# Attention scores computed for two heads at a time, inside the next head's projection

## The diff under test

`scores` now takes a pair of heads j (heads 2j and 2j + 1), waits until both have been evicted, and writes both into one PSUM bank, 256 columns each; bank 4 and bank 5 alternate by pairs. It is called from within `proj`, ahead of output tile 1 of head 2j + 2; the last pair comes behind the last projection. `s_sc` still counts heads, and `s_sev` now counts pairs. VectorE's `score_out` copies the 512 columns of a pair by one instruction, behind the squares of head 2j + 2. The hardware loops start one pair later.

```diff
--- before.py
+++ after.py
@@ -456,11 +456,13 @@
                           tile_position=(0, 32 * q))
             last.then_inc(s_mlp, 1)
 
-            def proj(h, i, s, first):
+            def proj(h, i, s, first, before=None):
 
 
                 pe.wait_ge(s_split, h * PIECES + i + 1)
                 for m in range(4):
+                    if m == 1 and before is not None:
+                        scores(h, *before)
                     if not first:
                         pe.wait_ge(s_pev, h * PROJ + 4 * i + m - 3)
                     elif m < 2:
@@ -473,17 +475,20 @@
                                       start=kt == 0 and j == 0, stop=kt == KT - 1 and j == 2)
                     last.then_inc(s_proj, 1)
 
-            def scores(h, i, s, first):
-
-                pe.wait_ge(s_pev, h * PROJ + 4 * i + 4)
+            def scores(h, j, first, bank=None):
+
+                bank = S0 + (j % 2 if bank is None else bank)
+                pe.wait_ge(s_pev, h * PROJ + 8 * j + 8)
                 if not first:
-                    pe.wait_ge(s_sev, h * HEADS + i - 1)
-                for g in range(HG):
-                    for q in range(QUADS):
-                        r = slice(g * P + 32 * q, g * P + 32 * q + 32)
-                        last = mm(ps[32 * q:32 * q + 32, S0 + s, g * SEQ:(g + 1) * SEQ], qk[0][s][:, r],
-                                  qk[1][s][:, r], start=True, stop=True, tile_position=(0, 32 * q))
-                last.then_inc(s_sc, 1)
+                    pe.wait_ge(s_sev, h * PAIRS + j - 1)
+                for s in range(2):
+                    for g in range(HG):
+                        for q in range(QUADS):
+                            r = slice(g * P + 32 * q, g * P + 32 * q + 32)
+                            at = slice((s * HG + g) * SEQ, (s * HG + g + 1) * SEQ)
+                            last = mm(ps[32 * q:32 * q + 32, bank, at], qk[0][s][:, r],
+                                      qk[1][s][:, r], start=True, stop=True, tile_position=(0, 32 * q))
+                    last.then_inc(s_sc, 1)
 
             for h in range(HALVES):
 
@@ -519,21 +524,21 @@
                     pe.wait_ge(s_ol, h * UNITS)
                 proj(h, 0, 0, True)
                 proj(h, 1, 1, False)
-                scores(h, 0, 0, True)
-                proj(h, 2, 0, False)
-                scores(h, 1, 1, True)
-                with pe.Fori(0, HEADS // 4 - 1) as i:
-                    for n in range(2, 6):
-                        proj(h, 4 * i + n + 1, (n + 1) % 2, False)
-                        scores(h, 4 * i + n, n % 2, False)
+                for j in range(2):
+                    proj(h, 2 * j + 2, 0, False, (j, True, j))
+                    proj(h, 2 * j + 3, 1, False)
+                with pe.Fori(1, HEADS // 4 - 1) as i:
+                    for j in range(2):
+                        proj(h, 4 * i + 2 * j + 2, 0, False, (2 * i + j, False, j))
+                        proj(h, 4 * i + 2 * j + 3, 1, False)
+                proj(h, HEADS - 2, 0, False, (PAIRS - 2, False, 0))
                 proj(h, HEADS - 1, 1, False)
-                scores(h, HEADS - 2, 0, False)
-                scores(h, HEADS - 1, 1, False)
+                scores(h, PAIRS - 1, False, 1)
 
 
                 pe.wait_ge(s_acc, h * PROJ + PROJ)
                 for c in range(CHUNKS):
-                    pe.wait_ge(s_sev, h * HEADS + HEADS - 1 + c)
+                    pe.wait_ge(s_sev, h * PAIRS + PAIRS - 1 + c)
                     mm(ps[:, S0 + c, :], ones[:], acc[:, 1, c * CHUNK:(c + 1) * CHUNK], start=True, stop=True)
                 for g in range(HG):
                     last = mm(ps[:, 3, g:g + 1], acc[:, 0, g * P:(g + 1) * P], ones[:, 0:1], start=True, stop=True)
@@ -857,20 +862,22 @@
                             dve.wait_ge(s_acc, h * PROJ + 4 * n + m - 3)
                             tt(a, a, sq[m][:], ALU.add).then_inc(s_acc, 1)
 
-                def score_out(n, s):
-                    dve.wait_ge(s_sc, h * HEADS + n + 1)
-                    ts(sc[:, bass.ds(n * HG * SEQ, HG * SEQ)], ps[:, S0 + s, 0:HG * SEQ], 1.0, None, ALU.mult
+                def score_out(j, bank):
+                    dve.wait_ge(s_sc, h * HEADS + 2 * j + 2)
+                    ts(sc[:, bass.ds(j * 2 * HG * SEQ, 2 * HG * SEQ)], ps[:, S0 + bank, :], 1.0, None, ALU.mult
                        ).then_inc(s_sev, 1)
 
                 squares(0, True)
-                with dve.Fori(0, HEADS // 2 - 1) as i:
-                    squares(2 * i + 1, False)
-                    score_out(2 * i, 0)
-                    squares(2 * i + 2, False)
-                    score_out(2 * i + 1, 1)
+                squares(1, False)
+                with dve.Fori(0, HEADS // 4 - 1) as i:
+                    for j in range(2):
+                        squares(4 * i + 2 * j + 2, False)
+                        score_out(2 * i + j, j)
+                        squares(4 * i + 2 * j + 3, False)
+                squares(HEADS - 2, False)
+                score_out(PAIRS - 2, 0)
                 squares(HEADS - 1, False)
-                score_out(HEADS - 2, 0)
-                score_out(HEADS - 1, 1)
+                score_out(PAIRS - 1, 1)
 
 
                 dve.wait_ge(s_tot, h + 1)
```

## The program it belongs to

```python
q = hidden_states @ Wq + bq            # 2048 rows x 512 -> 2048 x 4096
k = hidden_states @ Wk + bk
v = hidden_states @ Wv + bv
q = rms_norm(q, gq)                    # over all 4096 columns
k = rms_norm(k, gk)
...                                    # 32 heads of 128, 64 sequences of 32
attn = jnp.einsum('bhqd,bhkd->bhqk', q, k) * scale
attn = jax.nn.softmax(attn, axis=-1)
out = jnp.einsum('bhqk,bhkd->bhqd', attn, v)
return out @ Wo + bo
```

## Baseline

| | |
|---|---|
| median of the three runs | 1761.19 us |
| the three runs | 1757.29, 1761.19, 1762.19 us |
| span of the profiled execution | 1760.7 us |
| TensorE busy in the span | 1692.5 us, 96% |
| VectorE, ScalarE, GpSimd busy | 920.4, 628.4, 621.4 us |
| projection phases with scores (57 to 419 us and 857 to 1235 us): TensorE busy | 358.74 of 362 us and 374.83 of 378 us |
| granted TensorE clock in both | 1.00 |
| the chain of work that ended last: line 472 (projections), line 484 (scores) | 40%, 2% |

### Profiler output for the unedited kernel

The page is one execution under the profiler, slowest core; times in us unless marked ns, Lnnn a source line. Parts: engine busy times, 40 slices in busy tenths (PEclk is TensorE's granted clock), DMA queues, the critical chain, the costliest instruction groups (busy, mean ns, idle before and its releaser), DMA issues.

```text
span 1760.7 us, 32542 instructions
## 1 busy us (share of the span) xinstructions
PE 1692.5 (96%) x11973; PEld 1357.5 (77%) x11980; DVE 920.4 (52%) x1632; ACT 628.4 (36%) x1356; POOL 621.4 (35%) x296
## 2 busy tenths in 40 slices
PE   5999999998999999999999999999899999999966
PEld 5888888887888888888888888887788888888611
DVE  6432332336666676666432232224766676676566
ACT  3444444443323223223444444444223323223311
POOL 3433433447322443322233433445343342242012
PEclk8999999999999999999999999999999999999988
DMA  3111111112111111102211111112111110110798
GB/s 125 39 47 48 45 39 48 48 36 84 28 33 36 48 48 36 48 13 72 85 48 48 44 39 48 48 36 72 37 49 37 48 36 26 45 48 1 181 222 224
DMA packets 37062, 102.99 MB, mean 58 GB/s; under 512 B 3728, under 2 KB 3856, under 8 KB 37008
## 3 DMA queue, kind: packets, MB, share of 16 engines
q1 hardware_dynamic: 36720, 101.20, 20.1%
q0 software_dynamic: 144, 0.79, 0.1%
q10 hardware_dynamic: 144, 0.26, 0.1%
HBM read 93.85 MB, written 8.39 MB: 58 GB/s over the span
## 4 chain that ended last, share of the span: by engine, by line
PE 91%; DVE 4%; DMA 2%; SPq 2%; issue 1%; ACT 1%; ACTq 0%; DVEq 0%
PE ps L472 40%; PE ps L585 20%; PE ps L554 19%; PE ps L569 6%; PE ps L484 2%; DMA xim<-x_scratch 2%; SPq L307 1%; PE ps L600 1%; PE ps L510 1%; DVE bdb L818 0%; DVE sma L900 0%; SPq L315 0%; DVE mean L881 0%; PE ps L537 0%; DVE sma L910 0%
## 5 line engine op out<-in xcount | busy, mean ns | idle before, releaser
L472 PE MATMUL ps<-hTh,wv 128*128 128x512 f32 x2048 | 637.7, 393 | 4.3 <-issue 4.0
L858 DVE TENSOR_TENSOR acc<-acc,sq 128x512 f32<-128x512 f32 x248 | 211.8, 854 | 498.7 <-ACT qT L679 264.4
L472 PEld LDWEIGHTS ps<-hTh,wv 128*128 128x128 f32 x2048 | 379.6, 188 | 84.8 <-issue 6.2
L472 PE MATMUL ps<-hTl,wv 128*128 128x512 f32 x1024 | 398.9, 390 | 0.0
L554 PE MATMUL ps<-wv,hTh 128*128 128x512 f32 x1024 | 362.0, 397 | 5.3 <-ACT vt L708 5.3
L360 POOL TENSOR_TENSOR wv<-raw,ones 128x1024 fp32r<-128x1024 f32 x96 | 183.4, 1910 | 486.6 <-PE ps L472 471.3
L722 ACT ACTIVATE oh<-ps,bvp 128x128 fp32r<-128x128 f32 x512 | 159.7, 363 | 500.9 <-PE ps L569 500.9
L675 ACT ACTIVATE sq<-ps,hcur 128x512 f32<-128x512 f32 x256 | 176.5, 689 | 416.1 <-PE ps L472 410.0
L940 DVE SCALAR_TENSOR_TENSOR ol<-ps,cst,oh 128x128 fp32r<-128x128 f32 x512 | 155.8, 346 | 237.1 <-ACT oh L722 236.0
L363 POOL TENSOR_TENSOR wv<-raw,wv 128x1024 fp32r<-128x1024 f32 x96 | 255.3, 2659 | 7.5
L360 POOL TENSOR_TENSOR woh<-raw,ones 128x1024 fp32r<-128x1024 f32 x32 | 62.4, 1950 | 508.3 <-PE ps L585 508.3
(11 more groups left out here) (104 smaller groups left out, 1324.7 us busy)
## 6 DMA issues: line engine op xcount, KB each, us to landing
raw<-wqk SPq DMA_DIRECT2D x64, 512.0 KB, 3.6
raw<-wvo SPq DMA_DIRECT2D x64, 512.0 KB, 3.6
xim<-x_scratch SPq DMA_DIRECT2D x64, 256.0 KB, 14.1
sc<-x SPq DMA_DIRECT2D x2, 2048.0 KB, 10.0
xg<-x_scratch SPq DMA_DIRECT2D x16, 256.0 KB, 14.5
out<-zo SPq DMA_DIRECT2D x16, 256.0 KB, 13.3
x_scratch<-yacc SPq DMA_DIRECT2D x1, 2048.0 KB, 8.4
x_scratch<-yacc SPq DMA_DIRECT2D x2, 1024.0 KB, 9.1
```

The source lines that it names most:

```text
L472: last = mm(ps[:, m, :], a[s][:, w], b[:, kt, c * CHUNK:(c + 1) * CHUNK], start=kt == 0 and j == 0, stop=kt == KT - 1 and j == 2)
L858: tt(a, a, sq[m][:], ALU.add).then_inc(s_acc, 1)
```

## Forecast, written ahead of the run

TensorE was taken to bound both projection phases. Per half, 15 x 0.38 = 5.7 us saved less 0.35 us in the tail gave 5.35 us net, 10.7 us in all: forecast 1750.5 us, range 1747 to 1756.

## Measured

Run time went down by 0.88%.

The changed kernel takes 1745.4 us (median of 4 runs, 1743.46 to 1746.21); beside it the kernel before took 1760.33 us (4 runs, 1757.29 to 1762.19). The ratio is 0.9912, with a 95% interval of 0.9898 to 0.9926: 13 to 18 us faster. The forecast was 1750.5 us, with a range of 1747 to 1756: the gain is larger than the range allowed.

The account below looks back on a forecast made before the run.

Parts of the forecast that it names:

- the feared wait of TensorE before every pair: Projection phases: lagging evictions stall TensorE half a microsecond before each of 30 double blocks, 15 us, 1765.5 us; slower: 0.03.

## Afterwards

### Why the prediction had the right direction and too small a gain

The measured main cause: the changed kernel goes half as often from projection matmuls to score matmuls and back, and each passage there and back costs TensorE, which bounds the kernel in these phases, about 0.4 us. The "phases" are the two stretches, one in each half of the rows, from the first to the last projection matmul. With the two heads of a pair computed in two separate blocks again, all else as changed, the projection phases took 752.35 us in place of 739.89: 12.5 us of the 17.3 us that those phases lost. The other part, 5 us, is the edge of TensorE's loop. The kernel before, with only its loop turned so that the body ends behind a projection, had phases of 751.94 us in place of 757.20; the changed kernel, with its loop edge put back behind a score block, had 744.68 in place of 739.89.

The forecast of 1750.5 us, a gain of 10.7 us, point by point:

- **TensorE's stream bounds the projection phases, so what is taken out of it comes off the end: right.** The whole saving of both phases reached the end of the phases. The trace of the changed kernel shows no idle time before a projection matmul.
- **A score block costs 0.38 us for going in and coming out, once per block and not per head, so 15 blocks fewer save 5.7 us per half: right in kind, nearly right in size.** Away from the loop edges a single block costs 0.94 us: a gap of 1.02 us less the 0.227 us of an ordinary step (0.79), the second projection matmul behind the block, which starts 0.11 us late, and about 0.04 us in the next ones. The double block costs 1.57 - 0.227 + 0.115 = 1.46 us, where 1.51 had been forecast. Two singles less a double are 0.42 us, 6.3 us per half. With every pair split into two blocks again, the phases took 12.5 us more for both halves, which agrees.
- **All 30 blocks of a half priced alike, from one of them: this is the step that failed.** What the loop edges add, and the change takes away, stood in the sum at nothing. The block that was costed lay at 403.11 us, the exit of the loop, with a gap of 1.16 to 1.17 us. Six others in each half, where the loop body ended, had gaps of 1.40 to 1.46 us, the one at the loop's entry 1.13 us, the rest 1.01 to 1.06. TensorE's idle time "<-issue" before projection matmuls, 4.0 us in 12 times, was in the view of waits and was not put into the sum. 6 x 0.38 us, 0.13 us at the exit and 0.12 us at the entry make 2.5 us per half. They went because the change moved the projection of head 2j + 3 to the end of the loop body. With 6.3 + 2.5 = 8.8 us per half the sum is close to what the traces show (8.74 and 8.57), where 5.7 had been forecast. That the block's price of 0.94 us is nonetheless that of an ordinary one is luck: its gap was 0.14 us too long for an ordinary block, and the 0.15 us by which the matmuls behind the first one start late were left out.
- **The sum over partitions that ends a half starts 0.35 us later, as both last heads' scores now come behind the last eviction: right in direction, too large.** The tails, from the last projection matmul to the first value matmul, grew by 0.13 us each. Both heads' scores did start behind the last eviction (405.76 us), and the sum over partitions followed 1.26 us behind their start, not 1.51.
- **A pair's block waits for the last eviction of the head before and finds it done 1.3 us earlier; the wider copies cost nothing: right.** At one block of the changed kernel the eviction ends at 103.85 us and the scores start at 105.20. No double block inside the phases waits: all 30 have the same gap of 1.57 us, so the feared wait of TensorE before every pair did not come. With each pair copied out by two instructions in place of one, the phases took 0.5 us more.

By the traces the phases and tails gained 17.0 us; by the times the kernel gained 15 to 16 (14.9 by the medians, 15.5 by the ratio, 13 to 18 by its interval). The difference is within what the stages outside the change do from run to run: from the last value matmul to the end the traces show 124.6 us before, 126.8 after, and 123.4 to 127.9 in the four other kernels, which have the same code there.

The Trainium skill, in "TensorEngine Tiling (Array Packing)", section Key Properties, says that changing the tiling mode drains TensorE; the score matmuls use 32-column positions of the array and the projections all of it. This agrees with a price per passage, 0.42 us here for going in and out. The way back costs the same where the number format stays: the sum over ones, in plain f32 as the scores are, starts 1.26 us behind the start of a double block, a projection in the rounded format 1.25 us. That speaks against the format. It does not prove the mode: in the traces the weight loads on both sides of a block start only with their matmuls, where between projections they start 0.22 us ahead, and whether the mode alone forbids that was not run. Shown is the price of a passage; its mechanism is argued.

An edge of TensorE's loop costs about 0.38 us directly behind a score block and nothing behind a projection tile. The 64 score records of a head start within 0.56 us, the 12 matmuls of a tile take 2.7 us. "Advanced Engine Details and Errata" of the Trainium skill, sections Engine Queue Depths and Control Flow Timing, gives TensorE a queue of 64 instructions and a compare-and-branch about 108 ns. By these two figures alone, which is an estimate, even half a block ahead of it (0.28 us) would cover the branch; the runs show 0.38 us exposed, so an edge is more than that one branch here. Nor did 128 records ahead of it (1.13 us) hide more than 64. Whether it is the shortness of the matmuls or the way back to projections that exposes the edge, and what the 0.38 us consist of, no run here shows.

### What to carry to other kernels

Where blocks of small matmuls, here on 32-column positions of the array, are strewn between large ones, group them: what counts is the number of passages, here 0.4 us each on the engine that bounds the kernel. Let the body of a hardware loop end behind a run of large matmuls, not behind a block of small ones; turning the loop by half a step costs no work and gave 5 us here. And before one block's price is multiplied by a count, look at several of them, at those on the edges of a loop above all, and put every "issue" line of the bounding engine into the sum.

### What the runs showed of the hardware that was not expected

- A loop edge behind a double score block, 128 records long, exposed as much (0.38 to 0.50 us) as one behind 64 records (0.37 to 0.44 us). So the length of the run of short matmuls, between these two, does not hide it.
- The first projection matmul behind a score block is followed by the second after 0.33 to 0.34 us and not 0.227, in every kernel (0.30 to 0.31 us behind the block at the exit of a loop). This belongs to the price of a passage and is not seen in the gap itself.
- Before the first projection the granted clock of the same code differs between executions: its mean from 24 to 36 us is 0.63 in the trace of before and 0.87 in that of the changed kernel (each a mixture of 1.2 and 2.4 GHz), which starts its projections 1.9 us earlier. TensorE had been idle from 19 to 24 us in both. A kernel with the same change and doubled copies had 0.61 there and started its projections at 36.1 us, as the kernel before did. A single trace can carry 2 us of this that has nothing to do with a change.
